# Attention scores by 64-row halves of the TensorE array

## The edit

Keys are stored once for each key head, the same key in both halves of the partitions. A score matmul takes the 64 partitions of its head only, with 64-row slices of `qt` and `kt`. The mask is added by two matmuls of 64 rows instead of one of 128 (the identity and the mask tables are cut in two, and lie in both halves of the partitions). In `maximum` a job holds heads of one parity, hence one half, and the half has its own PSUM bank; the first query tile makes two jobs of two heads instead of one job of four, so a batch has 48 reductions instead of 44. In `scores` matmuls are issued in pairs, one of each half, that go to different banks. One copy of 128 partitions replaces two of 64 in `turn_k`, and the zeroing of `kt` is dropped.

```diff
@@ -57,9 +57,21 @@
 PACE = LIST + 3
 
 
-C_ID, C_BEFORE, C_MASK_KQ, C_MASK_QK, C_COS, C_SIN, C_EKEY, C_EOFF = 0, 128, 256, 384, 512, 544, 576, 584
-C_COL, C_T1, C_PART, C_SPARE = 592, 720, 752, 753
-C_END = 793
+C_ID, C_BEFORE, C_HALF, C_MASK_QK, C_MASK_KQ, C_COS, C_SIN, C_EKEY, C_EOFF = 0, 128, 256, 384, 512, 640, 672, 704, 712
+C_COL, C_T1, C_PART, C_SPARE = 720, 848, 880, 881
+C_END = 921
+
+
+def packed(table):
+
+    words = np.ascontiguousarray(table, np.float32).view(np.uint32) >> 16
+    return (words[:, 0::2] | (words[:, 1::2] << 16)).astype(np.uint32).view(np.float32)
+
+
+def by_halves(table):
+
+    both = table.reshape(2, HS, P).transpose(1, 0, 2).reshape(HS, 2 * P)
+    return packed(np.concatenate([both, both]))
 
 
 def constants():
@@ -68,8 +80,9 @@
     i = np.arange(P)
     c[:, C_ID:C_ID + P] = np.eye(P)
     c[:, C_BEFORE:C_BEFORE + P] = i[:, None] < i[None, :]
-    c[:, C_MASK_KQ:C_MASK_KQ + P] = np.where(i[None, :] >= i[:, None], 0.0, MASKED)
-    c[:, C_MASK_QK:C_MASK_QK + P] = np.where(i[None, :] <= i[:, None], 0.0, MASKED)
+    c[:, C_HALF:C_HALF + P] = by_halves(np.eye(P))
+    c[:, C_MASK_QK:C_MASK_QK + P] = by_halves(np.where(i[None, :] <= i[:, None], 0.0, MASKED))
+    c[:, C_MASK_KQ:C_MASK_KQ + P] = by_halves(np.where(i[None, :] >= i[:, None], 0.0, MASKED))
     inv = (1.0 / np.float32(10000.0) ** (np.arange(0, HD, 2, dtype=np.float32) / np.float32(HD))).astype(np.float32)
     ang = np.outer(np.arange(SEQ, dtype=np.float32), inv).astype(np.float32)
     cos = np.cos(ang).astype(np.float32).reshape(TPB, P, HD // 2).transpose(1, 0, 2)
@@ -149,8 +162,8 @@
         ident_b = sb("ident_b", [P, P], BF16)
         before_b = sb("before_b", [P, P], BF16)
         ones_b = sb("ones_b", [P, P], BF16)
-        mask_kq = sb("mask_kq", [P, P], BF16)
-        mask_qk = sb("mask_qk", [P, P], BF16)
+        halves = lambda at: cst[:, at:at + P].bitcast(BF16).rearrange("p (v c) -> p v c", v=2)
+        half_id, mask_qk, mask_kq = halves(C_HALF), halves(C_MASK_QK), halves(C_MASK_KQ)
         gain20 = sb("gain20", [P, NH + NKV])
         wqkv_t = sb("wqkv_t", [P, QKV])
         wproj_t = sb("wproj_t", [P, DIM])
@@ -554,9 +567,7 @@
                         if f == 0:
                             dve.wait_ge(S["few_loaded"], 16)
                             dve.tensor_copy(ident_b[:], cst[:, C_ID:C_ID + P])
-                            dve.tensor_copy(before_b[:], cst[:, C_BEFORE:C_BEFORE + P])
-                            dve.tensor_copy(mask_kq[:], cst[:, C_MASK_KQ:C_MASK_KQ + P])
-                            dve.tensor_copy(mask_qk[:], cst[:, C_MASK_QK:C_MASK_QK + P]).then_inc(S["consts_b"], 1)
+                            dve.tensor_copy(before_b[:], cst[:, C_BEFORE:C_BEFORE + P]).then_inc(S["consts_b"], 1)
 
                         ekey = bcast_at(cst[:, C_EKEY:C_EKEY + NE], 1, TILES)
                         pos = by_e(ps[:, LG, 256:512])
@@ -925,7 +936,7 @@
                 kn = t_("kn", [P, TPB, NKV, 2, HS], BF16)
 
                 qt = [t_(f"qt{i}", [P, NH // 2, SEQ], BF16) for i in range(2)]
-                kt = [t_(f"kt{i}", [P, 2 * NKV, SEQ], BF16) for i in range(2)]
+                kt = [t_(f"kt{i}", [P, NKV, SEQ], BF16) for i in range(2)]
                 v1 = [t_(f"v1{i}", [P, TPB, NKV, 32]) for i in range(2)]
                 negm = t_("negm", [P, TPB, NH], BF16)
                 nmt = t_("nmt", [NH, SEQ], BF16)
@@ -945,14 +956,14 @@
                 GROUPS = NKV
 
 
-                MAX = [(t, h, n, P * (t + 1)) for g in range(GROUPS) for t, n in enumerate((4, 2, 1, 1))
-                       for h in range(REP * g, REP * (g + 1), n)]
+                MAX = [(t, REP * g + r, n, P * (t + 1)) for g in range(GROUPS) for t, n in enumerate((2, 2, 1, 1))
+                       for r in range(REP // n)]
                 NM = len(MAX)
 
                 SCORES = [
                     [(0, 0, 0), (1, 0, 512)], [(2, 0, 0), (3, 0, 512)],
-                    [(0, 1, 0), (0, 3, 384), (1, 1, 512), (1, 3, 896)], [(2, 1, 0), (2, 3, 384), (3, 1, 512), (3, 3, 896)],
-                    [(0, 2, 0), (1, 2, 256), (2, 2, 512), (3, 2, 768)],
+                    [(0, 1, 0), (1, 1, 512), (0, 3, 384), (1, 3, 896)], [(2, 1, 0), (3, 1, 512), (2, 3, 384), (3, 3, 896)],
+                    [(0, 2, 0), (1, 2, 512), (2, 2, 256), (3, 2, 768)],
                 ]
                 NS = len(SCORES)
                 WHERE = {(r, k): (c, o) for c, lot in enumerate(SCORES) for r, k, o in lot}
@@ -1119,7 +1130,7 @@
                             part, o = ((0, 0), (0, 8), (0, 16), (1, 48), (1, 56), (2, 24))[n]
                             act.wait_ge(A["split"], 3 * b + part + 1)
                             if not late(b, 1) and n == 0:
-                                act.wait_ge(A["zeroed"], 2)
+                                act.wait_ge(A["zeroed"], 1)
                             act.copy(qn[:, :, :, o:o + HD], r_[part][:, :, 0:NH, :]).then_inc(A["qn_made"], 1)
 
                         def keep_v(b, p):
@@ -1139,11 +1150,7 @@
                         def turn_k(b, p, i):
 
                             act.wait_ge(A["k_turned"], 2 * b + i + 1)
-                            for u in range(2):
-                                rows = slice(u * HS, (u + 1) * HS)
-                                dst = kt[p][rows, 4 * i:4 * i + 4, :].rearrange("p (j u) c -> p j u c", u=2)[:, :, u, :]
-                                last = act.copy(dst, ps_b(BM)[rows, :].rearrange("p (j c) -> p j c", c=SEQ))
-                            last.then_inc(A["k_kept"], 1)
+                            act.copy(kt[p][:, 2 * i:2 * i + 2, :].rearrange("p a c -> p (a c)"), ps_b(BM)).then_inc(A["k_kept"], 1)
 
                         def keep_o(b, p, j):
                             g = GROUPS * b + j
@@ -1198,9 +1205,6 @@
                             last.then_inc(A["xa_made"], 1)
                             if not late(b, 1):
                                 dve.memset(qn[:], 0.0).then_inc(A["zeroed"], 1)
-                                for z in kt:
-                                    last = dve.memset(z[:], 0.0)
-                                last.then_inc(A["zeroed"], 1)
 
                         def square(b, p):
                             dve.wait_ge(A["squared"], b + 1)
@@ -1255,7 +1259,7 @@
                             t, h, w, keys = MAX[n]
                             dve.wait_ge(A["m_made"], NM * b + n + 1)
                             src = ps[:, BX + n % 2, 0:w * keys].rearrange("p (h k) -> p h k", k=keys)
-                            dve.tensor_reduce(negm[:, t, h:h + w], src, AX, ALU.max, negate=True).then_inc(A["m_reduced"], 1)
+                            dve.tensor_reduce(negm[:, t, h:h + 2 * w - 1:2], src, AX, ALU.max, negate=True).then_inc(A["m_reduced"], 1)
 
                         def turn_y(b, p, j):
 
@@ -1344,13 +1348,15 @@
                                 pe.wait_ge(A["m_reduced"], NM * b + n - 1)
                             elif n == 0 and late(b, 1):
                                 pe.wait_ge(A["m_kept"], b)
-                            bank = ps[:, BX + n % 2, :]
+                            u = h % 2
+                            bank, rows = ps[:, BX + u, :], slice(u * HS, (u + 1) * HS)
+                            assert u == n % 2
                             for i in range(w):
-                                head = h + i
-                                pe.matmul(bank[:, i * keys:(i + 1) * keys], qt[p][:, head // 2, t * P:(t + 1) * P],
-                                          kt[p][:, 2 * j + head % 2, 0:keys], start=True, stop=False)
-                                mm = pe.matmul(bank[:, (i + 1) * keys - P:(i + 1) * keys], ident_b[:], mask_qk[:],
-                                               start=False, stop=True)
+                                pe.matmul(bank[:, i * keys:(i + 1) * keys], qt[p][rows, h // 2 + i, t * P:(t + 1) * P],
+                                          kt[p][rows, j, 0:keys], start=True, stop=False)
+                                for v in range(2):
+                                    mm = pe.matmul(bank[:, (i + 1) * keys - P:(i + 1) * keys], half_id[rows, v, :], mask_qk[rows, v, :],
+                                                   start=False, stop=(v == 1))
                             mm.then_inc(A["m_made"], 1)
 
                         def place(b, p):
@@ -1366,11 +1372,18 @@
                             if late(n, 2):
                                 pe.wait_ge(A["exp_made"], n - 1)
                             bank = 2 * ((NS * j + c) % 2)
-                            for r, k, o in SCORES[c]:
-                                out_ = ps[:, bank + o // 512, o % 512:o % 512 + SEQ - k * P]
-                                pe.matmul(out_, kt[p][:, 2 * j + r % 2, k * P:(k + 1) * P], qt[p][:, 2 * j + r // 2, k * P:SEQ],
-                                          start=True, stop=False)
```

(13 more changed lines are left out.)

## The computation

```python
q = apply_rotary_emb(rms_norm(q), cos, sin) * q_gain[None, None, :, None]
k = apply_rotary_emb(rms_norm(k), cos, sin)
kr = jnp.repeat(k, rep, axis=2)                      # rep = 4
vr = jnp.repeat(v, rep, axis=2)
scores = jnp.einsum('bqhd,bkhd->bhqk', q, kr) * scale
scores = jnp.where(causal[None, None], scores, -inf)
probs = jax.nn.softmax(scores, axis=-1)
y = jnp.einsum('bhqk,bkhd->bqhd', probs, vr)
x = x + ternary_linear(rms_norm(y), w_proj)
```

## Baseline

| | before |
|---|---|
| median of 3 runs | 1126.02 us |
| profiled execution: time, span | 1131.69 us, 1129.9 us |
| TensorE matmuls busy | 932.7 us (83%) |
| TensorE weight loads busy | 696.8 us (62%) |
| VectorE busy | 746.5 us (66%) |
| ScalarE busy | 595.3 us (53%) |
| row maxima on VectorE (L1258) | 352 reductions, 217.6 us |
| matmuls of `maximum` with keys (L1350) and mask (L1352) | 512 each, 128.9 and 100.6 us by the records |
| matmuls of `scores` with keys (L1371) and mask (L1373) | 512 each, 108.9 and 93.5 us by the records |

### One profiled run, no edit

The page is one execution under the profiler, slowest core; times in us unless marked ns, Lnnn a source line. Parts: engine busy times, 40 slices in busy tenths (PEclk is TensorE's granted clock), DMA queues, the critical chain, the costliest instruction groups (busy, mean ns, idle before and its releaser), DMA issues. The chain is left out here.

```text
span 1129.9 us, 18638 instructions
## 1 busy us (share of the span) xinstructions
PE 932.7 (83%) x6703; PEld 696.8 (62%) x6755; DVE 746.5 (66%) x1452; ACT 595.3 (53%) x987; POOL 383.0 (34%) x338
## 2 busy tenths in 40 slices
PE   0899999999901577999989999999499999999960
PEld 0776887998801345555555555555287688899960
DVE  5566476788708686778777887671546656678850
ACT  2542355676601526778676776747344145567740
POOL 4000644257751202452515241000100154435674
PEclk9998999999955588999999999999789899999995
DMA  5202132134332000000000000000010213214324
GB/s 152 75 10 47 45 84 66 42 71 82 29 38 63 0 1 1 2 2 2 1 4 2 2 3 1 2 1 2 28 47 14 66 30 107 52 45 86 55 26 95
DMA packets 63325, 41.90 MB, mean 37 GB/s; under 512 B 12864, under 2 KB 57408, under 8 KB 63168
## 3 DMA queue, kind: packets, MB, share of 16 engines
q1 hardware_dynamic: 47680, 28.27, 8.6%
q0 software_dynamic: 14080, 10.82, 7.2%
q10 hardware_dynamic: 1472, 1.58, 0.4%
HBM read 26.63 MB, written 15.99 MB: 38 GB/s over the span
## 5 line engine op out<-in xcount | busy, mean ns | idle before, releaser
L1258 DVE TENSOR_REDUCE a_negm<-ps 128x1 bf16<-128x384 f32 (+3 forms) x352 | 217.6, 641 | 66.6 <-PE ps L1352 63.9
L457 ACT ACTIVATE silu<-ps 128x512 f32<-128x512 f32 (+1 forms) x256 | 132.9, 519 | 243.7 <-PE ps L809 243.4
L680 DVE TENSOR_TENSOR h<-ps,silu 128x512 f32<-128x512 f32 (+1 forms) x256 | 150.7, 589 | 166.6 <-ACT silu L457 162.7
L1165 ACT ACTIVATE a_pm<-ps 128x1024 f32<-128x1024 f32 x160 | 164.1, 1028 | 77.2 <-PE ps L1373 75.4
L686 DVE TENSOR_TENSOR h_lo<-h,h_hi 128x320 fp32r<-128x320 f32 (+1 forms) x224 | 147.6, 659 | 0.3
L401 POOL DMA_INDIRECT y_rows<-second,sidx x80 | 127.8, 1597 | 54.7 <-issue 41.9
L1350 PE MATMUL ps<-a_kt,a_qt 128*128 128x128 bf16 (+3 forms) x488 | 128.9, 309 | 15.9 <-DVE a_negm L1258 14.1
L463 ACT CAST h_hi<-h 128x320 fp32r<-128x320 f32 (+1 forms) x224 | 116.9, 522 | 7.5 <-DVE h L680 7.5
L1371 PE MATMUL ps<-a_qt,a_kt 128*128 128x384 bf16 (+3 forms) x484 | 108.9, 297 | 5.1 <-DMA a_qt<-a_nmt 3.9
L378 POOL DMA_INDIRECT first<-xn_rows,gidx x80 | 80.2, 1002 | 96.5 <-PE ps L809 84.2
L1350 PEld LDWEIGHTS ps<-a_kt,a_qt 128*128 128x128 bf16 x512 | 51.3, 101 | 95.3 <-DVE a_negm L1258 65.0
(11 more groups left out here) (227 smaller groups left out, 2085.5 us busy)
## 6 DMA issues: line engine op xcount, KB each, us to landing
xn_rows<-xn SPq DMA_DIRECT2D x16, 256.0 KB, 2.4
y_rows<-x SPq DMA_DIRECT2D x16, 256.0 KB, 2.3
wraw<-rg SPq DMA_DIRECT2D x16, 256.0 KB, 2.6
wraw<-ru SPq DMA_DIRECT2D x16, 256.0 KB, 3.0
wraw<-rd SPq DMA_DIRECT2D x16, 256.0 KB, 4.3
x<-x_in SPq DMA_DIRECT2D x4, 512.0 KB, 6.1
x<-y_rows SPq DMA_DIRECT2D x8, 256.0 KB, 5.1
out<-y_rows SPq DMA_DIRECT2D x4, 512.0 KB, 5.8
```

The lines of the kernel that those rows point to most:

```text
L457: act.activation(s_[:, n % 2, 0:width(n)], ps[:, 2 * (n % 2), 0:width(n)], ACT.Silu).then_inc(S["silu_made"], 1)
L680: dve.tensor_tensor(h_[:, n % SPLITS, 0:w], ps[:, 2 * (n % 2) + 1, 0:w], s_[:, n % 2, 0:w], ALU.mult)\
L1165: act.activation(pm[j % 2][:, c, :], ps[:, bank:bank + 2, :].rearrange("p b c -> p (b c)"), ACT.Exp, scale=SC).then_inc(A["exp_made"], 1)
L1258: dve.tensor_reduce(negm[:, t, h:h + w], src, AX, ALU.max, negate=True).then_inc(A["m_reduced"], 1)
```

## Expected

The prediction took TensorE's order of work to bound the attention, VectorE close behind. Scores saved 34 us; 27 came back, 19 from maxima and 8 from changes of shape, with VectorE's extra reductions mostly hidden: 1119 us, range 1098 to 1144.

## Timing with the edit

New time over old: 1.0275, so slower.

The changed kernel takes 1157.63 us in the median of four runs (1153.88 to 1161.6), the kernel before 1125.8 on the same chip: a ratio of 1.0275, 95% interval 1.023 to 1.032. The prediction was 1119 us, with a range of 1098 to 1144. The profiled execution took 1155.42 us, with a span of 1153.6.

A forecast was written before the change was run, and what follows sets the result against it.

The forecast's parts named there:

- Maxima get dearer by 27 us, of which a third is hidden: 19: In `maximum`, masks cost twice the columns: 27 us more, of which neighbouring jobs of the other half hide perhaps a third, leaving 19.
- Scores save 34 us, as pairs run side by side: In `scores`, paired halves need 4608 columns a group instead of 7168: 1.07 us less a group, 34 us in all.
- A change of shape of the array costs 0.1 us, 1 us a batch in all: At transposing and projecting jobs between 64-row jobs, changes of shape cost 1 us a batch, 8 us in all.
- The rival of the prediction: Short mask matmuls gain nothing from pairing, `scores` saves half, `maximum` pays in full: about 1150 us; slower had chance 0.35.

## Looking back

### Why the prediction was wrong

**The main cause** is the second mask matmul that a head's maximum needs once its array is 64 rows high. Left out of the changed kernel, with all else kept, the time falls from 1.0275 to 1.0103 of the kernel before, about 19 us of the 31 lost. The steady batch (from one copy of a batch's negated maxima to the next, TensorE at full clock) falls from 51.09 to 48.82 us; it was 48.90 before. Added to the kernel before at full height, together with the four extra reductions, it costs 3.9 us a batch, ratio 1.0263. The maxima lie in the chain TensorE, VectorE, TensorE over two banks, and there 2.84 of 3.4 us of TensorE's work count: so much shorter was the batch of the kernel before when the maxima's mask was left out. A half-height mask covers half of a contraction of 128, so its two halves must be added, and heads of one half run one after another. The Trainium skill, "TensorEngine Tiling (Array Packing)", section Theoretical Speedup, gives up to 2 times for a contraction of at most 64. The trace agrees for the scores, where two key matmuls of 384 columns in different halves took 0.17 us, the time of one before; the mask of a head has a contraction of 128, and gains nothing.

**"Maxima get dearer by 27 us, of which a third is hidden: 19."** Right in sign and in size: 19 us by the run without the second mask, and in the steady batch 2.27 us for 3.4 us of columns. Whether neighbouring jobs or waits hid the rest was not measured apart.

**"Scores save 34 us, as pairs run side by side."** This is the step that failed. Side by side they do run: two key matmuls of 384 columns took 0.17 us, and four of 128 took 0.11. That page of the Trainium skill, section Key Properties, says that tiles load and compute in parallel, and the trace agrees by these lengths. But the prediction took TensorE's order of work to bound the batch, and so counted all 34. With the scores paired and the maxima left over 128 rows the kernel took 0.9999 of the time before (0.9976 to 1.0023). First, not all of TensorE's time in scores is on the path: with 3.4 us a batch of score masks left out of the kernel before, the batch got 1.94 us shorter. Second, where scores of 64 rows stand between maxima of 128, a job wins 0.21 us by pairing and loses 0.10 at either change of shape. In the changed kernel maxima and scores have one shape and no gap between them; there, with one mask in the maxima, a batch still took 48.82 us. Of the 4.3 us of columns that the pairs save in a batch (1.07 for each of 4 groups of heads), an estimate of 2.7 went to 28 more changes of shape at transposes and projections. The rest shows as waiting: TensorE had no matmul in flight for 4.92 us of the batch instead of 3.05, and the loads of the maxima waited 11.2 us for VectorE instead of 6.6. This account is read from the traces; no run took the changes of shape out, or the four extra reductions.

**"A change of shape of the array costs 0.1 us, 1 us a batch in all."** Right for one change: 0.10 us each way beside the 0.05 that was due. The sum was too low as TensorE's time: the changed kernel has 62 changes a batch and the one before 34, which is about 2.7 us more. How much of that lay on the path was not measured. With the scores paired alone it is 69 changes, about 3.4 us more. That page of the Trainium skill, section Key Properties, says that changing the mode drains TensorE. The trace shows the delay of 0.10 us, and not what it consists of.

**What the prediction left out: the clock.** In the opening of the attention, up to the first copy of a batch's negated maxima, most of TensorE's work are the first batch's maxima. The kernel before was granted 0.83 of full clock between 390 and 420 us, the changed kernel 0.52. Its opening took 86.5 us instead of 75.8. With the first batch's maxima over 128 rows, and the same columns and matmuls, it took 76.7 us at a clock of 1.00. With 64 rows and one mask it stayed at half clock and took 83.6. So 8 to 10 us of the opening are the price of the height by way of the clock. In the whole time this is not shown clear of the scatter: the kernel with the first batch's maxima over 128 rows took 1151.82 us in the median (1141.1 to 1156.85) against 1157.63, and its profile lost the gain again in other stretches at half clock.

**Also left out: the loop's return.** The loop over batches jumps back once within the attention. The batch with this jump is 8 us longer than its neighbours in the changed kernel and 2.6 before. Part is a second idle time of TensorE of 2.78 us after the first score job, part half clock after it. Its cause is open. The number of instructions alone it isn't: of two kernels with 80 matmuls a group in maxima and scores, the one before the change with its masks in the maxima doubled had 2.4 us more in that batch than in a steady one, the changed one with a single mask there 10.4.

**The rival of the prediction** (short mask matmuls gain nothing from pairing, as each needs its own load, about 1150 us) came near the time by a mechanism that the trace denies: four of them take 0.11 us, the time of two before. That it was near is luck. The opening, the return and the mask together make the loss: with one mask left in the maxima of the changed kernel, 7.8 us of the opening and 7.7 of the batch with the return remain in the profile, against 1.9 won at the end. The mask's cost stood in the forecast; what it had wrong are the 34 us that the scores did not save, and what it lacked are the opening and the return.

### What to carry to other kernels

Before cutting an operation into halves of the array, count what it has to do twice: an additive mask by a matmul with the identity splits its contraction, and doubles in a job that has no partner of its own to run beside. Ask of each job whether its time is on the path (leave one part out and read the batch), and keep jobs that alternate at one shape: count the changes of shape before and after, as each cost about 0.10 us here. And read the granted clock of each stretch of its own, before and after.

### What the runs showed of the hardware that was not expected

Matmuls of half height left TensorE at half clock (1.2 of 2.4 GHz) in a stretch in which the same matmuls at full height, with the same columns, had the full one. From 390 to 420 us TensorE was busy for 24.80 us of 30 by the records with 64 rows, at 0.52; with 128 rows, of which half held zeros, it was busy for 21.80 us, at 1.00. At full height the clock of this stretch also went with the masks of the maxima: 0.61 without a mask (102 matmuls in the stretch), 0.83 with one (145), 1.00 with two (202). So the height is not all that counts.
